# Cross-attention and feed-forward on one core: keys' head by terms, the first round's engine orders, loads around v's third store, and the order of a branch's bodies

## What was changed

In the head, the first keys use banks 6 and 7, and their terms come grouped: those of the high parts of the context first, those of its low parts last, each with its own wait. ScalarE makes the pieces of wk_hi before it copies the keys, and its second piece after all of the context. TensorE's warm-up reads a block zeroed by VectorE, and the two extra products after the context are gone. In the first round ScalarE and GpSimd get orders of their own, in which the fourth exponential precedes the splitting of wo, and ScalarE makes the copies Y0 and Y1 of the transposed wd in VectorE's place. A third of the four loads of wo is issued before v's first store, and two heads of the loads of v_rest are issued after v's fourth store in place of before its third. The two bodies of TensorE's branch change places, with the condition turned round.

```diff
+ACT_FIRST = "Ta C0 C1 E2 O0 X E3 C2 WO C3 Tb E0 O1 E1 Y0 Y1".split()
+POOL_FIRST = "P2 Ta X P3 WO B Tb P0 P1 XS2".split()
+ACT_FILLS = "Y0 Y1".split()
...
-WARM_UP = (8, 2)
+WARM_UP = 9
...
             if j[0] == "k":
-                at = 2 * ((j[1] + 1) % 3)
+                at = 2 * ((j[1] + 1) % 3) if j[1] > 0 else 6
                 return [at, at + 1]
...
             load_ln(1)
-            load_wo(0, 1)
+            load_wo(0, 1, 2)
...
-                if r < 2:
-                    load_wo(2 + r)
+                if r == 0:
+                    load_wo(3)
                 if r == 1:
                     sp.wait_ge(s_vrow[0], 16)
                     load_v_whole(0)
-                    load_v_rest(0, 0)
+                    load_v_rest(0, 0, range(HR - 2))
                 if r == 3:
+                    load_v_rest(0, 0, range(HR - 2, HR))
                     load_v_rest(0, 1)
...
+            def first_keys(o, ws):
+
+                pe.wait_ge(s_wkh, 1)
+                for n2 in range(2):
+                    cols = slice(n2 * HC, (n2 + 1) * HC)
+                    rows_read = (HC - 1) // P if n2 == 0 else RC - 1
+                    pe.wait_ge(s_act, by_act[rows_read])
+                    for c in range(DC):
+                        mm(o[:, n2, :], wk_hi[:, c, ws], ct_hi[:, c, cols], start=c == 0, stop=False)
+                    if n2 == 0:
+                        pe.wait_ge(s_wkl, 1)
+                    for c in range(DC):
+                        mm(o[:, n2, :], wk_lo[:, c, ws], ct_hi[:, c, cols], start=False, stop=False)
+
+            def last_of_first_keys(o, ws):
+
+                for n2 in range(2):
+                    cols = slice(n2 * HC, (n2 + 1) * HC)
+                    pe.wait_ge(s_dve, by_dve[(HC - 1) // P if n2 == 0 else RC - 1])
+                    for c in range(DC):
+                        ins = mm(o[:, n2, :], wk_hi[:, c, ws], ct_lo[:, c, cols], start=False, stop=c == DC - 1)
+                return ins
...
-            with pe.If(inexact_here > 0):
+            with pe.If(inexact_here < 1):
+                first_round(PE_ORDER, stages_of(False))
+                other_rounds(PE_ORDER, stages_of(False), PE_END + PE_IN_PIECES)
+                finish(PE_END, stages_of(False))
+            with pe.Else():
                 first_round(PE_ORDER, stages_of(True))
                 other_rounds(PE_ORDER, stages_of(True), PE_END + PE_IN_PIECES)
                 finish(PE_END, stages_of(True))
-            with pe.Else():
-                first_round(PE_ORDER, stages_of(False))
...
             for n in act_jobs:
+                if jobs[n][0] == "k" and jobs[n][1] < 3:
+                    wk_part(jobs[n][1] + 2)
                 if n < first_v:
                     copy(n)
                 if jobs[n] == ("ctx", 0):
                     wk_part(0)
-                if jobs[n] == ("ctx", CTX_FIRST - 1):
+                if jobs[n] == ("ctx", RC - 1):
                     wk_part(1)
-                if jobs[n][0] == "k" and jobs[n][1] < 3:
-                    wk_part(jobs[n][1] + 2)
...
-            first_round(ACT_ORDER, stages)
+            first_round(ACT_FIRST, stages)
...
-            first_round(POOL_ORDER, stages)
+            first_round(POOL_FIRST, stages)
```

More of the change, by code:

```diff
@@ L250, in xattn_ffn_kernel @@
         s_wkh, s_wkl = sem("wk_hi_ready"), sem("wk_lo_ready")
+        s_warm = sem("warm_up_ready")
         s_wvh, s_wvl = sem("wv_hi_ready"), sem("wv_lo_ready")
@@ L299, in last_user @@
                 if isinstance(b, int) and b == 0 and n in stand_in:
-                    return s_dve, by_dve[stand_in[n]]
+                    m = stand_in[n]
+                    return (s_act, by_act[m]) if m in by_act else (s_dve, by_dve[m])
                 if not (isinstance(b, int) and b == 0):
@@ L360, in xattn_ffn_kernel @@
         dve_jobs += [job_of(s) for s in DVE_START if job_of(s) is not None]
-        dve_jobs += [copied_at[s] for s in DVE_ORDER if s in copied_at]
+        act_jobs += [copied_at[s] for s in ACT_FILLS]
+        dve_jobs += [copied_at[s] for s in DVE_ORDER if s in copied_at and s not in ACT_FILLS]
         by_act = {n: i + 1 for i, n in enumerate(act_jobs)}
@@ L575, in load_v_whole, with load_v_rest @@
                                  v_rows[whole_keys[r]].rearrange("k (h r d) -> k r h d", r=HALVES, d=DH)[:, r]).then_inc(v_in, 16)
-            def load_v_rest(n, r):
+            def load_v_rest(n, r, heads=range(HR)):
                 v_rows = v_scratch.rearrange("(b k) n -> b k n", k=K)[n]
@@ L580, in load_v_rest @@
                 rest_keys = (slice(0, NEW), slice(KEYS_WHOLE, K))
-                for j in range(HR):
+                for j in heads:
                     first = r * KEYS_WHOLE + j * NEW
@@ L675, in job @@
                     i = j[1]
-                    if i in WK_AT:
+                    ws = slice(i * P, (i + 1) * P)
+                    if i == 0:
+                        first_keys(o, ws)
+                    elif i in WK_AT:
                         pe.wait_ge(s_wkl, WK_AT.index(i) + 1)
-                    ws = slice(i * P, (i + 1) * P)
-                    for n2 in range(2):
+                    for n2 in range(2) if i > 0 else ():
                         cols = slice(n2 * HC, (n2 + 1) * HC)
-                        if i == 0:
-                            evacuated(pe, (HC - 1) // P if n2 == 0 else RC - 1)
                         for c in range(DC):
@@ L686, in job @@
                             ins = mm(o[:, n2, :], wk_lo[:, c, ws], ct_hi[:, c, cols], start=False, stop=c == DC - 1)
+                    if i == 0:
+                        ins = last_of_first_keys(o, ws)
                 if kind == "wq":
@@ L738, in warm_up @@
                 for _ in range(times):
-                    mm(ps[:, at, 0:P], ident[:], ident[:], start=True, stop=True)
+                    mm(ps[:, at, 0:P], tanh_g[:, 0, 0:P], tanh_g[:, 0, 0:P], start=True, stop=True)
             def transpose_largest():
@@ L745, in transpose_largest @@
                 nc.tensor.transpose(ps[0:1, bank["XT"], 0:P], largest_row[:], ident[:]).then_inc(s_rows, 1)
+            pe.wait_ge(s_warm, 1)
+            warm_up(7, WARM_UP)
             pe.wait_ge(s_ident, 1)
-            warm_up(7, WARM_UP[0])
             for n in range(first_v):
                 job(n)
-                if n == RC - 1:
-                    warm_up(7, WARM_UP[1])
             def claim(b, name):
@@ L978, in _ @@
                 finish(PE_END, stages_of(True))
-            with pe.Else():
-                first_round(PE_ORDER, stages_of(False))
-                other_rounds(PE_ORDER, stages_of(False), PE_END + PE_IN_PIECES)
-                finish(PE_END, stages_of(False))
         @block.scalar
@@ L1121, in _ @@
             start(ACT_START, stages)
-            first_round(ACT_ORDER, stages)
+            for name in ACT_FILLS:
+                stages[name] = ("ffn", None)
+            stages["fill"] = lambda name: copy(copied_at[name]) if name in ACT_FILLS else None
+            first_round(ACT_FIRST, stages)
             other_rounds(ACT_ORDER, stages, ACT_END)
@@ L1243, in _ @@
         def _(dve):
+            nc.vector.memset(tanh_g[:, 0, 0:P], 0.0).then_inc(s_warm, 1)
             def copy(n):
@@ L1420, in normalise_x1 @@
                 dve.wait_ge(ln_step, LN_STEPS * (b + 1))
+                if b == 0:
+                    dve.wait_ge(s_job, len(jobs))
                 for t in range(NT):
@@ L1484, in _ @@
             stages["BC"], stages["BR"] = ("start", largest_of_partition), ("start", exactness)
-            stages["fill"] = lambda name: copy(copied_at[name]) if name in copied_at else None
+            stages["fill"] = lambda name: copy(copied_at[name]) if name in copied_at and name not in ACT_FILLS else None
             start(DVE_START, stages)
```

## What the kernel has to compute

```python
def xattn(x, context, ln_gamma, ln_beta, w_q, w_kv, w_out, b_out, gate):
    xn = layernorm(x) * ln_gamma + ln_beta
    q = (xn @ w_q).reshape(B, SQ, 16, 64)
    k, v = split(context @ w_kv, 2)                       # per head
    attn = softmax(einsum('bqhd,bkhd->bhqk', q * 64 ** -0.5, k))
    out = einsum('bhqk,bkhd->bqhd', attn, v) @ w_out + b_out
    return out * tanh(gate[0])

def ffn(x, w_gate, w_up, w_down):                         # weights are int / 127
    return (silu(x @ w_gate.T) * (x @ w_up.T)) @ w_down.T

x = x + xattn(layernorm(x), ctx, ...)
x = x + ffn(layernorm(x), ...)
```

## Where the time went without the edit

| what | value |
|---|---|
| time, median of 3 runs | 306.92 us (306.81 to 306.97) |
| the profiled execution | 307.07 us, span 305.3 us |
| TensorE busy | 288.3 us, 94% of the span |
| VectorE busy | 232.0 us, 76% |
| GpSimd busy | 171.8 us, 56% |
| ScalarE busy | 157.5 us, 52% |
| chain that ended last | TensorE 85%, VectorE 5%, issue 3%, ScalarE 2% |

### One profiled run, no edit

The page is one execution under the profiler, slowest core; times in us unless marked ns, Lnnn a source line. Parts: engine busy times, 40 slices in busy tenths (PEclk is TensorE's granted clock), DMA queues, the critical chain, the costliest instruction groups (busy, mean ns, idle before and its releaser), DMA issues.

```text
span 305.3 us, 6752 instructions
## 1 busy us (share of the span) xinstructions
PE 288.3 (94%) x2511; PEld 264.6 (87%) x2511; DVE 232.0 (76%) x610; ACT 157.5 (52%) x310; POOL 171.8 (56%) x198
## 2 busy tenths in 40 slices
PE   7799999869797999999999999999999999999985
PEld 7798978667597889898989998899889898988974
DVE  1388897645689878987898788789878987886773
ACT  4365884626433762395358427743852494156052
POOL 2381775306874868296548727780967296417023
PEclk9999999979799999999999999999999999999999
DMA  7994128330243201201120121013011201020001
GB/s 185 385 368 126 38 73 274 146 95 0 105 140 119 62 20 40 68 21 39 42 70 2 38 75 34 2 41 97 11 29 36 84 3 37 8 69 2 2 9 60
DMA packets 26668, 23.32 MB, mean 76 GB/s; under 512 B 12602, under 2 KB 24866, under 8 KB 26634
## 3 DMA queue, kind: packets, MB, share of 16 engines
q1 hardware_dynamic: 26634, 22.86, 24.4%
HBM read 15.87 MB, written 4.62 MB: 67 GB/s over the span
## 4 chain that ended last, share of the span: by engine, by line
PE 85%; DVE 5%; issue 3%; ACT 2%; DMA 1%; POOL 1%; SPq 0%; DVEq 0%; POOLq 0%
PE ps L873 12%; PE ps L818 10%; PE ps L777 6%; PE ps L785 6%; PE ps L781 6%; PE ps L942 5%; PE ps L946 5%; PE ps L943 5%; PE ps L706 5%; PE ps L800 4%; PE ps L926 3%; PE ps L929 3%; PE ps L894 2%; PE ps L714 2%; PE ps L716 2%
## 5 line engine op out<-in xcount | busy, mean ns | idle before, releaser
L1190 POOL TENSOR_TENSOR probs<-probs,total 128x512 f32<-128x512 f32 x32 | 33.6, 1048 | 69.0 <-DVE total L1327 69.0
L1205 POOL TENSOR_TENSOR t_lo<-t_all,t_hi 128x1232 fp32r<-128x1232 f32 x16 | 45.7, 2853 | 3.9 <-ACT t_hi L1064 3.9
L1216 POOL TENSOR_TENSOR h_lo<-hid,h_hi 128x256 fp32r<-128x256 f32 x42 | 30.9, 737 | 29.8 <-ACT h_hi L1106 29.4
L1036 ACT COPY pt<-ps 128x512 f32<-128x512 f32 x32 | 18.9, 589 | 48.7 <-PE ps L800 48.7
L942 PE MATMUL ps<-wo_hi,o_hi 128*128 128x256 f32 x128 | 36.3, 283 | 0.0
L943 PE MATMUL ps<-wo_lo,o_hi 128*128 128x256 f32 x128 | 36.2, 283 | 0.0
L946 PE MATMUL ps<-wo_hi,o_lo 128*128 128x256 f32 x128 | 35.9, 281 | 0.0
L1310 DVE TENSOR_REDUCE top<-ps 128x4 f32<-128x308 f32 x64 | 28.7, 471 | 7.2 <-PE ps L785 7.0
L1052 ACT CAST o_hi<-ps 128x512 fp32r<-128x512 f32 x32 | 17.2, 590 | 29.6 <-PE ps L818 29.6
L1335 DVE TENSOR_TENSOR o_lo<-ps,o_hi 128x512 fp32r<-128x512 f32 x32 | 20.6, 685 | 14.1 <-ACT o_hi L1052 13.7
L785 PE MATMUL ps<-t_hi,xn_lo 128*128 128x308 f32 x128 | 29.1, 307 | 2.3 <-issue 2.3
(11 more groups left out here) (160 smaller groups left out, 841.2 us busy)
## 6 DMA issues: line engine op xcount, KB each, us to landing
x_ln<-in_x SPq DMA_DIRECT2D x8, 256.0 KB, 2.8
v_scratch<-v_out SPq DMA_DIRECT2D x4, 512.0 KB, 3.5
v_whole<-v_scratch SPq DMA_DIRECT2D x16, 128.0 KB
stream<-in_x SPq DMA_DIRECT2D x8, 256.0 KB, 2.8
x_rooms<-in_x SPq DMA_DIRECT2D x7, 256.0 KB, 7.9
out<-stream SPq DMA_DIRECT2D x7, 256.0 KB, 2.2
wk_raw<-in_L_xattn_w_kv SPq DMA_DIRECT2D x4, 256.0 KB, 4.9
wq_raw<-in_L_xattn_w_q SPq DMA_DIRECT2D x1, 1024.0 KB, 7.6
```

The costliest lines, as they stand in the source:

```text
L1190: nc.gpsimd.tensor_tensor(whole, whole, scale.to_broadcast([P, HR, HALVES, KEYS_WHOLE]), ALU.mult).then_inc(probs_done, 1)
L1205: nc.gpsimd.tensor_tensor(t_lo[:, :, cols], t_all[:, :, n, cols], t_hi[:, :, cols].bitcast(F32), ALU.subtract).then_inc(tlo_done, 1)
L1216: nc.gpsimd.tensor_tensor(h_lo[:, f, :], hid_of(b, f), h_hi[:, f, :].bitcast(F32), ALU.subtract).then_inc(hlo_done, 1)
```

## Forecast, written ahead of the run

TensorE was taken to bound the kernel, busy 94% of the span; savings of 1.5 + 2.0 + 1.3 + 0.6 + 0.3 = 5.7 us gave 301.2 us, between 298.8 and 304.0.

## Measured

Run time went down by 2.9%.

The changed kernel takes 297.89 us, median of 4 runs (295.3 to 298.29), against 306.95 us before (306.81 to 308.0, 4 runs): a ratio of 0.971 (95% interval 0.966 to 0.977), 9.1 us less. The profiled execution took 297.51 us with a span of 295.7 us. TensorE is busy 285.9 us, now 97% of the span.

What follows compares the result with a forecast made beforehand.

Steps and rivals of the forecast that it cites:

- Head: Up to 40 us: waits of first keys (about 1.0 us) and third keys (0.8 us) go; 1.5 us passes on.
- Branch: Behind the branch: TensorE's 2.30 us stand, read as code fetch for the far body; common body next saves 2.0 us.
- Exponential before wo: First round: of 2.18 us before GpSimd's fourth softmax normalisation, 1.3 us go with ScalarE's exponential first.
- wd_t off VectorE: First round: VectorE's wd_t copy, 0.68 us before the x1 normalisation, leaves VectorE, saving 0.6 us.
- Clock: First round: shorter stands may spare some lost clock, 0.83 and 0.94 granted in two stretches; only 0.3 us counted.
- The way to the other side: First values: late v_rest loads, lower clock and a new code fetch cost more, giving 308.0 us; slower 0.05.

## Looking back

### Why the prediction had the right side, but fell short by more than a third

I forecast 5.7 us less, 301.2 us with 298.8 as the lowest; measured were 9.1 us less, 297.89 us. The main cause of the measured outcome is that TensorE stands still for 7.2 us less before the transpose of the first x1: up to there it is idle for 12.1 of 96.8 us before and for 4.9 of 85.6 us after. By stretch of the two traces, the head is 2.75 us shorter, the stretch behind the branch 3.53, that before the fourth transpose of probabilities 1.79 and that before the first x1's 1.03, against 0.88 us of a new wait and 0.2 us elsewhere. Two stretches of half clock that are gone, less one that came in the tail, add 1.6 us. Most places were named rightly; the failed step is the size of nearly every term of the sum, above all the head (1.5 us in place of 2.75), the branch (2.0 in place of 3.53) and the clock (0.3 in place of 1.6).

- **Head: 1.5 us forecast, 2.75 measured.** I put the first keys' wait of 0.62 us at 1.0, the third keys' of 1.01 at 0.8, and let 1.5 of the 1.8 pass on. The first keys start 1.65 us earlier: they no longer wait for the low parts of the context, the two warm-up products ahead of them are gone, and the context's transposes end 0.74 us earlier. The last is in part not the change's doing, as their speed differs between kernels with the same head. From there to w_q's transposes another 1.10 us go, so these start 2.75 us earlier, and so does the end of v. Nothing was lost on the way: TensorE sets the pace there. The five traces with the old head end v between 58.63 and 59.02 us, the three with the new one between 56.05 and 56.28, so the head gives 2.4 to 3.0 us. With the head alone the kernel took 302.28 us against 306.29, a gain that holds the branch's shorter stretch too.
- **Branch: 2.0 us forecast, 3.53 measured.** I counted only the stand of 2.30 us that the profile puts down to no wait. The 1.10 us in front of the first transpose of probabilities, laid by the profile at a copy of v_out, belong to the jump as well: with the two bodies changed round and nothing else, the stretch from the end of v to the second transpose fell from 5.92 to 2.38 us, with both stands gone. That the far body is the cause is shown by cutting the first body to one matmul and leaving the order: 2.38 us again, and two 16 KB packets of code fewer. The Trainium skill, "Runtime: NRT & Kernel Launch", section "Instruction fetch mechanics", says the same: code is prefetched in sequence in blocks of 16 KB, and a taken branch to a target outside the window held forces a fetch before execution goes on. The trace agrees, with the 2.30 us in front of a matmul that waits for no data.
- **What I had not seen: the parts overlap.** The branch's stretch also shortens when only the head (4.33 us) or only v's loads (4.62 us) change. Without the swap of the bodies, all the rest of the change leaves 4.42 us; the swap then gives 2.03 us at the branch, and 0.97 of these are spent waiting for v_rest. So in the whole change the swap is worth about 1.1 us, alone about 3.5 us in the trace. One by one the swap, the head, v's loads and the orders take 4.6, 4.0, 1.4 and 4.9 us off the kernel, together far more than the 9.1 us of the whole. The shorter stretch goes with an earlier fetch: before, the two packets of code start 1.4 us ahead of v's end and 2.4 us behind it; with the head alone, v's loads alone, and all but the swap, they start 1.9 to 2.3 us ahead and 1.1 to 1.2 us behind. Why they start earlier is not settled. Moving v's loads changes nothing but when transfers are issued, so the transfers bear on it; how the head does it was not tested.
- **Exponential before wo: 1.3 us forecast, 1.79 measured; wd_t off VectorE: 0.6 forecast, 1.03 measured.** Both mechanisms held. With ScalarE's and GpSimd's new orders alone the two stretches shorten by 1.80 and 1.07 us, and the kernel took 301.39 us against 306.29. The exponential's gain is nearly all of the 1.90 us that splitting wo takes on ScalarE; I had cut it for no reason that the trace gave. For wd_t I counted one copy of 0.68 us; two of them, 1.28 us, stood ahead of the x1 normalisation.
- **Clock: 0.3 us forecast, 1.6 net in the two traces.** Two stretches of half clock, behind the branch's stand and behind the wait for the fourth transpose, had cost 1.50 and 1.46 us; they are gone, and one of 1.37 us came in the tail behind two waits of 0.8 and 0.5 us that both kernels have. Of the 1.46 us full clock alone would have given only 0.77: three kernels with GpSimd's old order and full clock there wait 0.55 us for wo_lo, which the slow clock had hidden, and the new order takes that wait away. My sum had no such term. Runs of one kernel differ in the number of such stretches: with v's loads alone changed, the runs at a mean granted clock of 1.000 took about 303.1 us, those at 0.994 about 305.0 us. The changed kernel took 295.3 us in its one run at 1.000 and 297.5 to 298.3 us in the three others. I should have priced the half clock that the profile before showed, with 0.83 granted from 60 to 70 us and 0.94 from 70 to 80: 0.17 and 0.06 of 10 us are 2.3 us.
- **The way to the other side: happened, but small.** I named a wait for v_rest, whose last loads now stand behind v's fourth store, as the way to a slower kernel, and left it out of the sum. It came, 0.88 us in front of the first values, with no half clock behind it. The new jump at the end of the first body cost nothing that shows: from the start of VectorE's last results to the end of the span it is 3.2 us in both kernels.

### What to carry to other kernels

Put the body that is taken next to the branch: a far one cost TensorE 1.9 to 3.5 us here, and part of that was booked as a wait for another engine's copy. When a chain is TensorE's own work from a wait to the next stage, take the wait at full price; when it is a wait on a transfer, look at what the parts of a change share before adding them. Compare runs at the same granted clock: one half-clock stretch, 1.4 to 1.5 us in the traces and 1.9 us between runs here, is as large as most of the effects. And look at what a slow stretch hides: a wait for another engine can come out behind it when it goes.

### What the runs showed of the hardware that was not expected

A stand of 1.9 us in front of the same matmul was followed by half clock in two kernels (the kernel before, and the one with the bodies changed round) and by full clock in three others (with the head alone, v's loads alone, and the first body cut short): the length of the stand does not settle it. And the cost of the same far jump was not fixed: the stretch that holds it took 5.92 us in the kernel before, 4.62 with other loads around it and 4.33 with an earlier head, against 2.38 without it, and its packets of code started earlier, against the end of v, where it was shorter.
